# Keys transposed one group ahead, a first softmax left unnormalised, and edge logits in two buffers

## Chip, core and metric

The kernel runs on one core of a Trainium2 chip. The core has five engines that run their own instruction streams and wait for each other on semaphores: PE (TensorE, matrix products and transposes), DVE (VectorE), ACT (ScalarE), POOL (GpSimd, which here issues all gathers) and SP (SyncE, which issues most plain transfers). The metric is device time in microseconds (us) of one execution.

## What is computed

The reference takes 3125 nodes of 128 features and 53125 directed edges, sorted by destination, and computes two graph stages with residuals. The first is a typed attention; the second embeds the nodes and runs two attention convolutions with four heads, whose logits have a term per edge (`a_edge`) made from the edge's weight alone. Cut to what matters here:

```python
h = relu(layernorm(x))
scores = sum(Q[dst] * (K[src] @ W_edge[edge_type]), -1) / scale * mu[edge_type]
exp_s = exp(scores - seg_max[dst]);  seg_sum = segment_sum(exp_s, dst)
attn = exp_s / (seg_sum[dst] + 1e-10)
x = x + segment_sum(V[src] * attn[:, None], dst)
# second stage, for each of two layers g1, g2
tw = clip(tanh(relu(layernorm(w[:, None] @ ta_w1 + ta_b1)) @ ta_w2 + ta_b2), -3, 3)
a_edge = ((tw @ W_edge).reshape(-1, 4, 32) * att_edge).sum(-1)
loop_attr = segment_sum(tw, dst) / max(deg, 1)     # gives the self loop its a_edge
alpha = softmax over dst of leaky_relu(a_src[src] + a_dst[dst] + a_edge)
```

## The kernel before

**Tiling.** Edges are cut into 416 tiles of 128. Four tiles (512 edges) are a group, g = 0 to 103 (Q = 104), and four groups are a super-tile, s = 0 to 25 (NSUP = 26). For the softmax an edge array is laid out as 104 rows of 512 edges, one group a row, and a per-destination maximum or sum is a scan along each row (`tensor_tensor_scan` with the mask `cont`, 1 where the destination stays the same) plus a carry from row to row (`carry_over`, which needs two small PE transposes, done in `carried`).

**Stages.** (1) Set-up and a table of keys and values of every node and edge type, up to 130 us. (2) `walk1`, 130 to 683 us: scores of stage one, and edge logits for stage two. (3) The first softmax, 683 to 706 us. (4) `walk2`, 724 to 858 us: sums of weighted values. (5) The dense part of stage two. (6) Two attention layers, in which POOL gathers source rows one tile at a time (L605).

**walk1.** POOL gathers super-tile s into `kv_buf[s % 2]`, sixteen gathers of one tile each (L539), with one small instruction ahead of them (L528, "ticks"). Before it starts it waits until the keys of super-tile s-2 have been transposed (`kT`), its values stored to DRAM (`spill`) and the indices are there (`idx`, copied by DVE in the first group of super-tile s-2). PE does five things for a group: T (L932), four transposes of the gathered keys; m1 (L937), the first product of the edge branch; m3 (L913), the edge logits of the group before, from the tanh result of the group before; kq (L946), the products of keys and queries; m2 (L952), the second product of the edge branch. Their order in the program is T, m1, m3, kq, m2. ACT does for a group: the copy of the transposed keys (L680), a relu behind m1 (L684), and the tanh behind m2 (L688). DVE copies the edge logits (8 rows of 512) from PSUM to the buffer `aeb` (L1619) and reduces kq to scores (L1628). SP, for each super-tile: loads the rates that m1 reads (`rate_in`, L381), stores the values (L387) and stores `aeb` to DRAM (L394). There is one `aeb` for a super-tile, so that DVE's copy of the first group of the next one waits until SP's store has landed (`ae_out`).

At the end of the first two super-tiles DVE also works out where each node's edges begin (`rank_part`); its last part reads 24 indices through register loads (`borders`, L1185) in three batches of eight copies (L1648), ahead of the next super-tile's `idx` copy.

**First softmax.** DVE: running maximum, back from the ends (so every edge has its destination's maximum), subtract, `exp` on ACT, running sum, back from the ends again, add 1e-10, reciprocal, multiply. PE transposes the result back (L979), DVE copies it to `sc` (L1680, semaphore `sm0`), clears the accumulators (L1685) and builds one-hot matrices scaled by `sc`.

**Loads of stage four.** SP waits for `sm0` and then issues the load of all edge logits (L425, 1664 KB) and behind it the loads of four super-tiles of values (L433, 1 MB each); the next ones wait for PE (`sum`).

**walk2.** For each super-tile DVE makes twelve of the sixteen one-hots (L1692), ACT four, and PE does sixteen products that add into PSUM (L1006). Within the first six super-tiles DVE also sums the eight edge logits: scans before super-tile 3, the carry between 3 and 4, a copy into another order (L1704) between 4 and 5; SP stores that (L438) and POOL gathers each node's sums from it (L574, 25 gathers). After super-tile 5 DVE makes 24 further one-hots through register loads (L1710). At the end one instruction adds the sums to `x` (L1718).

## Time and profile before

| | |
|---|---|
| median of 3 runs | 2188.59 us (2185.55 to 2188.93) |
| profiled execution, its own time | 2192.94 us, span 2191.2 us |
| busy: PE / DVE / ACT / POOL | 1481.4 / 1406.7 / 667.0 / 1397.0 us |
| share of the chain that ended last: POOL / issue / PE / DVE / DMA / ACT | 51 / 19 / 15 / 7 / 6 / 2 % |
| granted TensorE clock, mean | 0.801 |

Busy times overlap, so no sum of them is the span. The chain that ended last follows, from the last instruction back, what released each step; its shares say which engine's work would have to become shorter. "Issue" is time in which an engine waited for nothing that the profile shows. Times in the rows are measured from the start of the span.

### The profile page before, as it was taken

Reading aid. Unit: us, or ns where it says so; the run is one execution under the profiler, and the core shown is the slowest. Engines: PE = TensorE matmul, PEld = TensorE weight load, DVE = VectorE, ACT = ScalarE, POOL = GpSimd, SP = SyncE. Lnnn points to the kernel's source line nnn. Section 1 sums busy time; section 2 is a strip of 40 time slices with the busy share of each in tenths; the row PEclk is TensorE's granted clock in tenths of the full one; section 3 lists DMA queues with packets and bytes.
Section 4 is the critical chain, followed back from the end, with each engine's and each line's share of the span. In section 5 each row is a group of like instructions: output and inputs, shape, how many; then the busy total and the mean of one; then the engine's idle time right before and its main releaser. Section 6 shows DMA issues by size and latency. Waiting matters only on the chain.

```text
span 2191.2 us, 33672 instructions
## 1 busy us (share of the span) xinstructions
PE 1481.4 (68%) x9668; PEld 1123.8 (51%) x9669; DVE 1406.7 (64%) x3899; ACT 667.0 (30%) x1007; POOL 1397.0 (64%) x1475
## 2 busy tenths in 40 slices
PE   5978888788784587756641688865656605888654
PEld 2634444344342586555541577755556504777553
DVE  5835433333336796659988777745689977777547
ACT  2323333333332453447750000000567601000004
POOL 1357777777775040067777777777577777777772
PEclk9989998989997798766655899987555557999875
DMA  4986555555453674035562422221255535222211
GB/s 119 376 283 167 160 165 165 147 170 167 145 171 95 216 246 165 1 116 139 139 150 61 139 53 53 54 52 32 72 154 138 144 77 165 53 54 54 53 42 31
DMA packets 154888, 272.86 MB, mean 125 GB/s; under 512 B 30673, under 2 KB 99050, under 8 KB 146207
## 3 DMA queue, kind: packets, MB, share of 16 engines
q1 hardware_dynamic: 100530, 153.17, 22.5%
q0 software_dynamic: 52544, 114.44, 19.6%
q10 hardware_dynamic: 1722, 4.07, 0.8%
q8 instruction: 53, 0.87, 0.2%
q14 instruction: 39, 0.32, 0.0%
HBM read 194.31 MB, written 77.24 MB: 124 GB/s over the span
## 4 chain that ended last, share of the span: by engine, by line
POOL 51%; issue 19%; PE 15%; DVE 7%; DMA 6%; ACT 2%; DVEq 0%; SPq 0%; POOLq 0%; ACTq 0%
POOL ring L605 37%; POOL ring L539 12%; PE ps L1006 4%; DMA ring<-kv_table,idx 2%; PE ps L884 2%; DMA v_spill<-ring 2%; POOL al L612 1%; PE ps L946 1%; PE ps L845 1%; PE ps L913 1%; PE ps L1067 1%; PE ps L887 1%; DMA ring<-v_spill 1%; PE ps L1057 1%; ACT node L739 1%
## 5 line engine op out<-in xcount | busy, mean ns | idle before, releaser
L605 POOL DMA_INDIRECT ring<-row_table,idx x832 | 812.3, 976 | 253.8 <-issue 252.5
L991 PE MATMUL ps<-ring,wk 128*128 128x128 f32 x3328 | 453.9, 293 | 168.2 <-DVE wk L1853 158.5
L991 PEld LDWEIGHTS ps<-ring,wk 128*128 128x128 f32 x3328 | 416.0, 202 | 205.9 <-issue 204.5
L539 POOL DMA_INDIRECT ring<-kv_table,idx x416 | 394.8, 949 | 128.9 <-issue 125.6
L1853 DVE TENSOR_SCALAR wk<-iota,relbT 128x256 f32<-128x256 f32 x832 | 276.0, 378 | 156.2 <-PE ps L991 154.8
L1107 PE MATMUL ps<-A,oh 128*128 128x100 bf16 x2496 | 208.0, 270 | 126.0 <-ACT oh L776 124.3
L1107 PEld LDWEIGHTS ps<-A,oh 128*128 128x128 bf16 x2496 | 187.4, 134 | 146.5 <-issue 125.1
L1619 DVE COPY ring<-ps 8x512 f32<-8x512 f32 x103 | 69.9, 679 | 241.3 <-PE ps L913 217.0
L946 PEld LDWEIGHTS ps<-ring 128*128 128x128 f32 x832 | 114.1, 213 | 101.5 <-issue 101.5
L1775 DVE TENSOR_REDUCE weights<-wk 128x800 f32 (+1 forms) x104 | 164.1, 1578 | 0.1
L584 POOL DMA_INDIRECT starts_d<-nst,starti x50 | 50.8, 1016 | 171.9 <-DVE nst L1393 160.4
L804 ACT ACTIVATE ps<-weights 128x512 f32<-128x512 f32 (+1 forms) x8 | 4.1, 516 | 502.4 <-DVE ring L1842 502.4
L688 ACT ACTIVATE ring<-ps,tacol 128x512 f32<-128x512 f32 x104 | 71.5, 687 | 253.6 <-PE ps L952 242.8
L774 ACT ACTIVATE oh<-src,ipart 128x1024 bf16<-128x1024 bf16 x104 | 119.3, 1147 | 84.6 <-DMA src<-lo_d 84.4
L1842 DVE TENSOR_TENSOR ring<-ring,ps 128x2048 f32<-128x2048 f32 x50 | 114.0, 2280 | 47.4 <-DMA ring<-row_table,idx 47.0
L1628 DVE SCALAR_TENSOR_TENSOR ps<-iota,relT,ps 128x128 f32<-128x128 f32 x416 | 120.8, 351 | 35.5 <-PE ps L946 35.5
L1790 DVE TENSOR_TENSOR wk<-ps,ohh 128x400 f32<-128x400 f32 x208 | 109.8, 569 | 42.2 <-PE ps L1107 28.2
L946 PE MATMUL ps<-ring 128*128 x832 | 135.2, 311 | 0.3 <-ACT ring L680 0.3
L1006 PE MATMUL ps<-ring 128*128 128x128 f32 x832 | 107.8, 294 | 39.0 <-DMA ring<-v_spill 19.9
L932 PEld LDWEIGHTS ps<-ident,ring 128*128 128x128 f32 x416 | 54.4, 151 | 154.3 <-issue 154.3
L932 PE MATMUL ps<-ident,ring 128*128 128x128 f32 x416 | 69.2, 293 | 88.8 <-DMA ring<-kv_table,idx 77.4
L913 PE MATMUL ps<-ring,Wm 128*8 128x512 f32 x208 | 118.4, 653 | 14.3 <-DVE ring L1619 4.9
(313 smaller groups left out, 2148.6 us busy)
## 6 DMA issues: line engine op xcount, KB each, us to landing
v_spill<-ring SPq DMA_DIRECT2D x26, 1024.0 KB, 5.7
ring<-v_spill SPq DMA_DIRECT2D x26, 1024.0 KB, 5.0
src<-lo_d SPq DMA_DIRECT2D x104, 256.0 KB
kv_table<-ring SPq DMA_DIRECT2D x16, 1024.0 KB, 4.5
ring<-row_table,idx POOLq DMA_INDIRECT x832, 2.6
kv_table<-node SPq DMA_DIRECT2D x8, 1024.0 KB, 5.4
ring<-kv_table,idx POOLq DMA_INDIRECT x440, 3.0
starts_d<-node SPq DMA_DIRECT2D x2, 1664.0 KB
```

What stands on the lines that cost most here:

```text
L539: pool.indirect_dma_start(kv_buf[h][:, j, :], None, kv_table, bass.IndirectOffsetOnAxis(ap=idx[:, h * SUP + j:h * SUP + j + 1], axis=0)).t ...
L605: pool.indirect_dma_start(rows[:, s, j, :], None, row_table[l], bass.IndirectOffsetOnAxis(ap=idx[:, s * SUP + j:s * SUP + j + 1], axis=0)) ...
L774: act.activation(oh16[h][:, :], src16[h][:, :], ACT.Abs, bias=ipart[:, 0:1]).then_inc(S("lo_abs"), 1)
L913: pe.matmul(bank(6)[0:H2, :], Wm[:, :, :].rearrange("p l h -> p (l h)"), tw[gg % 2], start=True, stop=True).then_inc(S("m3"), 1)
L932: t = pe.transpose(bank(gg % 2)[:, j * P:(j + 1) * P], kv_buf[h][:, gg % GPS * TPR + j, 0:P], ident[:, :])
L946: mm = pe.matmul(bank(2 + gg % 2)[:, j * P:(j + 1) * P], kTb[gg % 2][:, j * P:(j + 1) * P], QT[:, ds(w[gg % 2 * TPR + j], P)], start=True, ...
L991: mm = pe.matmul(acc[:, ds(block * P + half * P, P)], onehot[:, half * P:(half + 1) * P], row, start=False, stop=True, skip_group_check=True)
L1006: mm = pe.matmul(acc[:, ds(w[j % 8] * P, P)], onehots[k][:, j * P:(j + 1) * P], v_buf[k][:, j, :], start=False, stop=True, skip_group_chec ...
L1107: mm = pe.matmul(bank(2 * h + j // TPR)[:, j % TPR * NB * H:(j % TPR + 1) * NB * H], oh16[h][:, j * P:(j + 1) * P], A3[:, m, :], start=(m ...
L1628: s = v.scalar_tensor_tensor(G, iota[:, 0:P], relT[:, ds(g * TPR + j, 1)], G, ALU.is_equal, ALU.mult, accum_out=sc[:, ds(g * TPR + j, 1)])
L1775: v.tensor_reduce(aT[:, ds(u * UNIT, UNIT), 0:H], prod, AX.X, ALU.add).then_inc(S("asel"), 1)
L1853: i = v.tensor_scalar(wk2[pr % 2][:, j * 2 * P:(j + 1) * 2 * P], iota[:, :], relbT[:, t:t + 1], None, ALU.is_equal)
```

## The change

Three things are changed.

- In `walk1` PE transposes the keys of group g+1 between m3 and kq of group g (`turn_keys`); at a super-tile's last group this is the first group of the next one, with the wait for its gathers. ACT takes the keys of g+1 between the relu and the tanh of g.
- The softmax stops after `exp`: the one-hots carry the unnormalised weights, and the sum of the weights per destination is computed as a ninth row beside the eight edge logits (`raw9`, `sum9`), stored to a table of its own (`den_d`), gathered per node by POOL (25 more gathers into `den`) and applied as its reciprocal where the sums are added to `x`, now in 25 instructions of 128 columns. Seven of the eight scans of edge logits are moved: six into the softmax, in places where DVE waits for PE or ACT, one after the third super-tile of `walk2`.
- The edge logits have two buffers, by the parity of the super-tile. Their load is in two parts: 96 rows after the store of super-tile 23, ahead of SP's work for super-tile 25, and the last 8 rows at the end. The loads of the first two super-tiles of values are issued when the last keys are transposed, ahead of the last store of logits; the other four follow the second load of logits. The scans wait for both parts (`ae_in` at 32).

Cut to its core:

```diff
-        aeb = ring[0:H2, free1:free1 + GPS * ROW]
+        aeb = [ring[0:H2, a:a + GPS * ROW] for a in (free1, 12 * SUP * P // 2)]
...
+            EARLY = (NSUP - 2) * GPS
+            walk1(NSUP // 2 - 1, 0, False, True)
             for h in range(2):
-                walk1(NSUP // 2 - 1, h, False, True)
-            ae_store(NSUP - 1)
+                sp.wait_ge(S(f"ae_out{h}"), 16 * (NSUP // 2 - 1))
+            ae_load(0, EARLY)
+            walk1(NSUP // 2 - 1, 1, False, True)
+            sp.wait_ge(S("spill1"), 16 * NSUP // 2)
+            sp.wait_ge(S("kT"), Q)
+            for s in range(2):
+                load_v(s, s)
+            ae_store(NSUP - 1, 1)
...
-            sp.wait_ge(S("ae_out"), 16 * NSUP)
-            sp.wait_ge(S("sm0"), 1)
-            sp.dma_start(scan_tile(0, 2), aedge_d.rearrange("h (q c) -> q h c", c=ROW)).then_inc(S("ae_in"), 16)
-
             for h in range(2):
-                sp.wait_ge(S(f"spill{h}"), 16 * NSUP // 2)
...
+                sp.wait_ge(S(f"ae_out{h}"), 16 * NSUP // 2)
+            ae_load(EARLY, Q)
+
+            sp.wait_ge(S("spill0"), 16 * NSUP // 2)
+            sp.wait_ge(S("kq"), Q)
+            for s in range(2, 6):
                 load_v(s, s % 4)
...
+            for b in range(NB):
+                n = LAST if b == NB - 1 else P
+                pool.indirect_dma_start(den[0:n, b:b + 1], None, den_d,
+                                        bass.IndirectOffsetOnAxis(ap=endi[0:n, b:b + 1], axis=0)).then_inc(S("sums_in"), 16)
...
+            def turn_keys(i, gg, first, last):
+                h, g = gg // GPS, 2 * GPS * i + gg
+                if last and h == 1:
+                    pe.wait_ge(S(f"late{gg - GPS}"), 64)
+                elif gg % GPS == 0:
+                    pe.wait_ge(S(f"got{h}"), (i + 1) * 16 * SUP)
+                if not (first and gg < 2):
+                    pe.wait_ge(S("kT_sb"), g - 1)
+                for j in range(TPR):
+                    t = pe.transpose(bank(gg % 2)[:, j * P:(j + 1) * P],
+                                     kv_buf[h][:, gg % GPS * TPR + j, 0:P], ident[:, :])
+                t.then_inc(S("kT"), 1)
...
+            def edge_sums():
+
+                v.wait_ge(S("ae_in"), 32)
+                for h in range(H2 - 1):
+                    c.did(v.tensor_tensor_scan(sum9[:, h, :], cont[:, :], raw9[:, h, :], 0.0, *SUM))
+                    yield
...
-            v.wait_ge(S("exp"), 1)
-            running_sum(1, M, lambda h: X[:, 0, :])
-            from_ends(1, Z, lambda h: M[:, 0, :])
-            step(v.tensor_scalar(Z[:, 0, :], Z[:, 0, :], 1e-10, None, ALU.add))
-            step(v.reciprocal(Z[:, 0, :], Z[:, 0, :]))
-            v.tensor_tensor(X[:, 0, :], X[:, 0, :], Z[:, 0, :], ALU.mult).then_inc(S("attn"), 1)
...
+            v.wait_ge(S("sums_in"), 32 * NB)
+            step(v.tensor_scalar(den[:, :], den[:, :], 1e-10, None, ALU.add))
+            step(v.reciprocal(den[:, :], den[:, :]))
             v.wait_ge(S("sum"), NSUP + 1)
-            v.tensor_tensor(fl(nodes[0]), fl(nodes[0]), acc[:, 0:NW], ALU.add).then_inc(S("x1"), 1)
+            for b in range(NB):
+                i = v.scalar_tensor_tensor(nodes[0][:, b, :], acc[:, b * P:(b + 1) * P], den[:, b:b + 1], nodes[0][:, b, :], ALU.mult, ALU.add)
+                if b < NB - 1:
+                    c.did(i)
+            i.then_inc(S("x1"), 1)
```

**PE at the end of the second super-tile (groups 7 and 8).** Before: L932 is T, L937 m1, L913 m3, L946 kq, L952 m2, L960 and L961 belong to the node borders, and `got0` (L926) is the wait for the next super-tile's gathers.

```order
L937 MATMUL ps<-ring,lhs 128x512 [waits relu]
L913 MATMUL ps<-ring,Wm 8x512 [waits tanh,ae]
L946 ISA [waits score,kT_sb]
...
L952 MATMUL ps<-ring,taw 128x512 [waits tanh,relu]
L960 MATMUL ps<-startf,shift 128x25 [waits rank_dve]
L961 MATMUL ps<-startf,corner 128x24
L962 UNCONDITIONAL_BRANCH
L962 ISA
L926 ISA [waits rate_in0,got0]
L926 TENSOR_LOAD d
...
L932 MATMUL ps<-ident,ring 128x128 [waits kT_sb]
```

Now, with L967 for m1, L940 for m3, L951 for T, L980 for kq and L986 for m2:

```order
L967 MATMUL ps<-ring,lhs 128x512 [waits relu]
L940 MATMUL ps<-ring,Wm 8x512 [waits tanh,ae]
L951 MATMUL ps<-ident,ring 128x128 [waits kT_sb,got0]
L951 MATMUL ps<-ident,ring 128x128 x3
L980 ISA [waits score,kT_sb]
...
L986 MATMUL ps<-ring,taw 128x512 [waits tanh,relu]
L995 MATMUL ps<-startf,shift 128x25 [waits rank_dve]
L996 MATMUL ps<-startf,corner 128x24
L997 UNCONDITIONAL_BRANCH
L997 ISA
L962 ISA [waits rate_in0]
L962 TENSOR_LOAD d
```

T of group 8, with its wait, has moved ahead of kq and m2 of group 7; in every group T stands behind m3 instead of ahead of m1, and the register load (TENSOR_LOAD) stands ahead of m1.

**SP at the end of walk1.** Before, from super-tile 24 on: L381 loads rates, L387 stores values, L394 stores edge logits, L425 loads them all, L433 loads values.

```order
L381 DMA ring<-rate_d 18x1x2048 [waits m1]
L387 DMA v_spill<-ring 2048x1x128 [waits got0]
L394 DMA aedge_d<-ring 8x2048 [waits ae]
L381 DMA ring<-rate_d 18x1x2048 [waits m1]
L387 DMA v_spill<-ring 2048x1x128 [waits late2,late3,late1,late0]
L394 DMA aedge_d<-ring 8x2048 [waits ae] x2
L425 DMA node<-aedge_d 104x8x512 [waits sm0,ae_out]
L433 DMA ring<-v_spill 128x2048 [waits spill1,spill0]
```

Now (L387 rates, L393 values, L400 logits, L416 the loads of logits, L421 loads of values):

```order
L400 DMA aedge_d<-ring 8x2048 [waits ae]
L416 DMA node<-aedge_d 96x8x512 [waits ae_out1,ae_out0]
L387 DMA ring<-rate_d 18x1x2048 [waits m1]
L393 DMA v_spill<-ring 2048x1x128 [waits late2,late3,late1,late0]
L400 DMA aedge_d<-ring 8x2048 [waits ae]
L421 DMA ring<-v_spill 128x2048 [waits kT,spill1]
L421 DMA ring<-v_spill 128x2048
L400 DMA aedge_d<-ring 8x2048 [waits ae]
L416 DMA node<-aedge_d 8x8x512 [waits ae_out1,ae_out0]
L421 DMA ring<-v_spill 128x2048 [waits kq,spill0]
```

The large load of logits now stands ahead of the last rates, and two loads of values ahead of the last store of logits.

**DVE in the softmax.** Before, from the subtraction of the maximum (L1672) to the copy into `sc` (L1680):

```order
L1672 TENSOR_TENSOR node<-node 104x512 [waits dve]
L1194 SCALAR_TENSOR_TENSOR node<-cont,node 104x512 [waits exp]
...
L1172 SCALAR_TENSOR_TENSOR node<-pre,ps,node 104x512 [waits carB]
L1213 SCALAR_TENSOR_TENSOR node<-contn,node 104x512 [waits dve]
...
L1676 TENSOR_SCALAR node<-node 104x512 [waits dve]
L1677 RECIPROCAL node<-node 104x512 [waits dve]
L1678 TENSOR_TENSOR node<-node 104x512 [waits dve]
L1680 COPY sc<-ps 128x4x104 [waits wb]
```

Now, from the first scan (L1712) on:

```order
L1712 SCALAR_TENSOR_TENSOR node<-pen,node 104x512 [waits dve]
L1196 MEMSET carry 1x1
L1705 SCALAR_TENSOR_TENSOR node<-cont,node 104x512 [waits ae_in]
L1203 SCALAR_TENSOR_TENSOR carry<-rowf,ps 1x104 [waits carT]
L1705 SCALAR_TENSOR_TENSOR node<-cont,node 104x512
L1207 SCALAR_TENSOR_TENSOR node<-prepen,ps,node 104x512 [waits carB]
...
L1718 TENSOR_TENSOR node<-node 104x512 [waits dve]
L1705 SCALAR_TENSOR_TENSOR node<-cont,node 104x512 x2
L1722 COPY sc<-ps 128x4x104 [waits wb]
```

The second half of the softmax is gone, and six scans of edge logits (L1705) stand in the first half and behind it; the first of them carries the wait for the loaded logits.

## Rows read from the trace of the kernel before

**Rows 1.** Timeline (start us, us, instruction), POOL, the starts of super-tiles 3 and 4.

```profile
192.01 0.20 POOL L528 TENSOR_TENSOR ticks<-ticks 128x1 f32<-128x1 f32 x1
...
212.12 0.21 POOL L528 TENSOR_TENSOR ticks<-ticks 128x1 f32<-128x1 f32 x1
```

**Rows 2.** Timeline, one group of walk1 and the next m3.

```profile
654.68 0.60 PE L932 MATMUL ps<-ident,ring 128*128 128x128 f32 x4
...
655.21 0.38 PE L937 MATMUL ps<-ring,lhs 18*128 18x512 bf16 x1
...
655.71 1.02 PE L913 MATMUL ps<-ring,Wm 128*8 128x512 f32 x2
...
656.66 1.16 PE L946 MATMUL ps<-ring 128*128 x8
...
657.65 1.02 PE L952 MATMUL ps<-ring,taw 128*128 128x512 f32 x2
...
658.72 0.69 ACT L688 ACTIVATE ring<-ps,tacol 128x512 f32<-128x512 f32 x1 [2.08 <-PE ps L952]
...
659.55 1.02 PE L913 MATMUL ps<-ring,Wm 128*8 128x512 f32 x2
```

**Rows 3.** The instructions of line 926: duration in ns, min/median/max.

```profile
L926 PEldq TENSOR_LOAD <-d x52: 588/592/1833, 156.2 to 664.4; - x52
```

**Rows 4.** Timeline, PE: first transposes of super-tile 2, in brackets the idle time before.

```profile
194.72 1.11 PE L932 MATMUL ps<-ident,ring 128*128 128x128 f32 x4 [4.11 <-DMA ring<-kv_table,idx]
```

**Rows 5.** Timeline, the last two super-tiles of walk1.

```profile
645.96 0.31 SPq L394 DMA_DIRECT2D aedge_d<-ring  x1
...
650.17 0.68 DVE L1619 COPY ring<-ps 8x512 f32<-8x512 f32 x1 [2.60 <-DMA aedge_d<-ring]
...
666.19 0.60 PE L932 MATMUL ps<-ident,ring 128*128 128x128 f32 x4
...
670.12 0.68 DVE L1619 COPY ring<-ps 8x512 f32<-8x512 f32 x1 [7.21 <-DMA aedge_d<-ring]
...
679.10 1.02 PE L952 MATMUL ps<-ring,taw 128*128 128x512 f32 x2
```

**Rows 6.** Timeline: POOL's start of super-tile 2, kq of group 7, third border batch.

```profile
171.57 0.25 POOL L528 TENSOR_TENSOR ticks<-ticks 128x1 f32<-128x1 f32 x1 [1.78 <-PE ps L932]
...
188.13 1.16 PE L946 MATMUL ps<-ring 128*128 x8
...
200.07 0.96 DVE L1648 COPY idx<-kvT 128x1 int32 x8 [4.72 <-issue]
```

**Rows 7.** Timeline, DVE's eight scans behind the load of all edge logits.

```profile
720.29 9.03 DVE L1194 TENSOR_TENSOR_SCAN node<-cont,node 104x512 f32<-104x512 bf16 x8 [1.64 <-DMA node<-aedge_d]
```

**Rows 8.** The last chain in order of time (start us, us, what), softmax to walk2.

```profile
682.73 0.65 DVE node L1668
...
691.56 0.64 ACT node L697
...
704.80 0.90 DVE sc L1680
...
706.22 17.46 DMA ring<-v_spill
...
724.63 13.82 PE ps L1006 x96
```

**Rows 9.** The same chain, within walk2 and at its end.

```profile
739.92 4.76 DVE node L1172 x7
744.71 3.17 DVE ring L1692 x12
...
772.60 17.31 PE ps L1006 x128
...
857.71 3.50 DVE node L1718
```

**Rows 10.** The instructions of line 574: duration in ns, first and last start.

```profile
L574 POOL DMA_INDIRECT ncol<-ends_d,endi x25: 943/978/1577, 763.4 to 794.1; - x25
```

144 lines of the change are left out of this document (80 added, 64 removed).

## The prediction

> **What bounds the kernel now.** The shares of the last chain (table above) give POOL 51%: gathers in walk1 and in the two attention layers. The timeline of POOL shows why: super-tile follows super-tile every 20.11 us [rows 1], sixteen gathers back to back. In walk1 a faster PE or DVE therefore gains nothing by itself; what counts is whether POOL has to wait, and what is left once the last gather has landed. From there to the first sums of walk2 the chain runs through PE, DVE and one transfer of 17.46 us [rows 8], with POOL nearly idle. In the layers behind it nothing is changed; whatever is won or lost ahead of them moves the end by the same amount.
>
> The second thing to see is a loop inside one group of walk1 [rows 2]. m3 starts at 655.71, kq 0.95 later, m2 another 0.99 later, the tanh 1.07 after m2's start; it takes 0.69, and the next m3 starts 0.14 behind it, at 659.55: 3.84 us in all. T and m1 lie in the shadow of the tanh: T starts at 654.68 and m1 at 655.21, both between m2 and m3. So PE looks full, but its pace is a chain of latencies.
>
> **The change, part by part.**
>
> *Order of PE.* T, 0.53 us from its start to that of m1 [rows 2], goes from the tanh's shadow to between m3 and kq, into the loop. The period becomes 3.84 + 0.53 = 4.37 us, and PE idles some 0.7 us ahead of each m3. ACT's key copy, moved ahead of the tanh, is done before m2 is. A super-tile needs 4 x 4.37 = 17.5 us, still below POOL's 20.1. POOL may start super-tile s+2 when T of the last group of s is done. Gathers arrive 194.72 - 192.01 = 2.7 us behind the end of a super-tile's issue [rows 1, 4], of which 0.6 is a register load that now no longer stands ahead of T [rows 3]. T of the fourth group then ends 0.53 + 0.99 - 0.99 + 3 x 4.37 = 13.6 us later, POOL comes 20.1 - 2.1 = 18.0 later: 4.4 us to spare. Where PE starts at half clock (T takes 1.11 instead of 0.60 [rows 4, 2]) the first group costs about 3 us more, which leaves 1.4. Cost in the steady loop: 0.
>
> *The first two super-tiles.* kq and m2 of a super-tile's last group are now queued behind T of the next, that is, behind its gathers. For group 7 DVE's border work waits with them. kq(7) ended at 188.13 + 1.16 = 189.3 [rows 6]; now T(8) can start at 194.1, and at half clock T and kq take about 1.1 and 2, so it ends at 197.1, 7.8 us later. The borders ended at 200.07 + 0.96 = 201.0 [rows 6], so now at 208.8. Behind them DVE copies logits (0.68), m3(8) needs that, and T(11) ends 4.37 + 0.95 + 0.53 us after m3(8): 215.4. POOL wants it for super-tile 4 at 212.1 [rows 1]: a wait of 3.3 us on the bound. If the register loads (4.72 us for the third [rows 6]) are shorter, it is 0; if PE has fallen to half clock, 6. Against it, POOL's wait at super-tile 2 (1.78 us for T(3) [rows 6]) shrinks by about 1.2, since T(3) stands ahead of kq(2). I take **+2.1**, from -1.2 to +5.
>
> *The tail of walk1.* Before, m2(103), the last, started at 679.10; T(103) would have followed T(102) at 666.19 + 3.84 = 670.0, and m2(103) at 673.0, had DVE not waited for the single buffer (7.21 us idle, until 670.12) [rows 5]: 6.1 us, which the second buffer removes. But from the arrival of super-tile 24 the old order needed 7 x 3.84 + 2.97 us to m2(103) (T to m2 is 2.97 [rows 2]), and the new one needs 1.52 for kq and m2 of group 95, then 8 x 4.37 - 0.53: 29.9 + 6.1 against 36.0. The two cancel; the register load gives **-0.6**, from -4.8 (T in some other shadow, period unchanged) to +1.5 (half clock).
>
> *The early load of logits.* Its 96 rows are 12/13 of a load that was issued at 705.7 and let the scans start at 720.29 [rows 8, 7]: 14.6 us, gathers running beside it; so at most 13.5. SP issues it when the store of super-tile 23 has landed (such a store: 645.96 to 650.1, 4.2 us [rows 5]), at about 652.2; it waits there, with the rates of super-tile 25 queued behind it. The logits landed before the values issued behind them: 720.29, then PE at 724.63 [rows 7, 8]. If rates also come last, they are there at 652.2 + 12 + 1.5 = 665.7, while m1(100) is due at about 662.6. **+3.0**, from 0 (rates overtake it) to +5.2.
>
> *Softmax.* From DVE's copy of the scores (682.73) to the end of the copy into `sc` it took 23.0 us, of which 8.8 up to `exp` [rows 8]. The first half stays, with four scans of 1.13 [rows 7] put in, some 1.2 of them hidden in waits for PE: 3.3. Behind the subtraction two scans (2.3) cover `exp` and the transposes, and the copy takes 0.9: 15.4 in all. New is the wait for both loads in the first scan. DVE gets there at 684.6; the last store leaves at 682.7, lands 4.2 later, and a small load takes 3 more: 690, some 5.5 to 6 us of waiting, with the maximum's carry and `exp` queued behind it on DVE and everything else behind those. If the two loads of values issued 5 us before the store delay it, each adds up to 3.4. 15.4 + 6.0 - 23.0 = **-1.6**, from -3.6 to +5.
>
> *Values in time.* PE started walk2 18.9 us after `sc` (705.7 to 724.63 [rows 8]), because the loads were issued only then. Now DVE's sign (0.4), clearing 3328 columns (like 3200 in 3.50) and twelve one-hots (3.17) [rows 9] end the wait: 7.1 us. Three super-tiles of PE take 13.82 [rows 8], so the carry comes at +20.9 instead of +32.7; DVE is ready for it at +20.0. From there to the steady stream (34.1 us, to 772.60 [rows 9]) everything stays, but for a ninth row in the carry, 0.68 [rows 9]. **-11.1**, from -8 to -15 (DVE's register loads there vary).
>
> *Sums of their own.* The 25 further gathers, 1.28 us each [rows 10], make 64 us of POOL from about 753: done by 818, the products end near 846. Nothing waits as long as those 28 us are there. The final add was one instruction of 3.50 us; 25 instructions of 128 columns at 3.17 / 12 = 0.26 [rows 9] take 6.6: **+3.1**, from 0 to +4.5. The Trainium skill (VectorE: DVE Perf Modes, the section on the TRN2 errata) says that many small tiles pay a fixed cost per instruction, with (N + 151) / 0.96 ns for an fp32 operation; an estimate by it is 7.3 us for the 25, +3.8, and the row of one-hots comes near it.
>
> Sum: 2.1 - 0.6 + 3.0 - 1.6 - 11.1 + 3.1 = **-5.1 us**. Against the profiled execution, 2192.94, that is 2187.8; this one lies 4.35 above the median, 2188.59, to which the same difference gives **2183.5**.
>
> **Rivals.**
>
> 1. *The new stalls don't come*: short register loads, rates that overtake the large load. Then 2.1 and 3.0 fall away: 2178.4. For it: POOL's issue does not depend on SP, and two of the three border batches waited under 2 us. Against: values landed in order behind the logits.
> 2. *T costs nothing in the loop.* Only if the tanh did not release m3, which the constant 0.14 us speaks against. The tail gives 4.2 more, but the rates would be due 2.1 earlier: 2181.
> 3. *The wait for logits takes the place of the wait for values.* If the last store and the small load each land behind 2 MB of values and beside 24 gathers, DVE waits 13 us instead of 6: 2190.5. For it: loads in one queue landed in order here. The Trainium skill (DMA: Bandwidth & Descriptors, Queues, rings and completion order) says that each DMA engine takes the descriptors of one ring in order, but that completion isn't first in, first out; by it the small store waits behind its share of the values. Against: those leave 5 us ahead of it.
> 4. *Slower: POOL begins to wait for T in the steady loop.* The place is POOL's start of each super-tile; it decides when T of the fourth group comes over 1.4 us later than in a super-tile begun at half clock, which happens if the shorter idle gaps now inside each group keep PE at half clock for a second one. One us of waiting in each of 22 super-tiles gives 2205.5. Against: 4.4 us to spare at full clock, and less idle time ahead of each super-tile than before.
>
> **How the numbers follow.** A measurement of this kernel tells 0.2%, 4.4 us, from no change: the bounds are 2184.2 and 2193.0. Forecast 0.50, at 2183.5 with some 3 us to both sides, 0.28 of it faster and 0.22 the same; rival 1 0.15 and rival 2 0.08, faster; rival 3 0.15, the same; rival 4 0.12, slower. Faster 0.51, same 0.37, slower 0.12. The range 2175 to 2193 takes in the first four with their bounds and leaves out rival 4 and a little at the lower end.
>
> **What would show it.** Right: m3 follows m3 in 4.4 us; POOL's tick of super-tile 4 comes 3 us late and no later one does; PE waits for rates at group 100; DVE waits 6 us for the loaded logits in the softmax; PE starts walk2 7 us after `sc`. Wrong: a period of 3.8, POOL idle at each super-tile, PE still waiting for values, or DVE waiting for the 50 gathers at the end.

## The result, and the profile after

| | before | after |
|---|---|---|
| median of 16 runs each | 2188.9 us (2183.22 to 2193.38) | 2182.15 us (2178.44 to 2187.02) |
| ratio of the runs | | 0.9966, 95% interval 0.9957 to 0.9976 |
| profiled execution | 2192.94 us, span 2191.2 | 2178.87 us, span 2176.8 |
| busy: PE / DVE / ACT / POOL | 1481.4 / 1406.7 / 667.0 / 1397.0 | 1449.8 / 1402.4 / 674.7 / 1423.0 us |

By the ratio the changed kernel is 7.4 us faster (5.3 to 9.4), by the medians 6.8. The two profiled executions lie 14 us apart, twice as much, so the difference of the traces has to be cut into stretches first. The marks are the same instructions in both timelines; "forecast" is the sum of the prediction's terms for that stretch.

| stretch | before | after | difference | forecast |
|---|---|---|---|---|
| POOL's first tick to its tick of super-tile 4 | 82.54 | 85.51 | +2.97 | +2.1 |
| to the tick of super-tile 25 | 428.72 | 427.86 | -0.86 | 0 |
| to DVE's last copy of logits | 41.21 | 40.72 | -0.49 | -0.6 + 3.0 |
| to the end of the copy into `sc` | 23.63 | 21.12 | -2.51 | -1.6 |
| to the start of PE's steady stream | 66.92 | 56.45 | -10.47 | -11.1 |
| to the start of the final add | 85.11 | 84.13 | -0.98 | 0 |
| to the first statistics behind it | 4.48 | 7.55 | +3.07 | +3.1 |
| sum | 732.61 | 723.34 | -9.27 | -5.1 |

Behind the last mark, where both kernels run the same instructions, before needs 1329.0 us and after 1323.6. That is no effect of the change: the same stretch took 1323.0 to 1329.5 us in the twelve profiled executions below, the longest in one whose front was slowed. So 5.4 of the 14 us between the two traces are scatter.

The page's chain of work that ended last has turned over, too (section 4, after):

```profile
PE 31%; DVE 18%; POOL 17%; DMA 14%; issue 10%; ACT 8%; SPq 1%; DVEq 0%; POOLq 0%; ACTq 0%
```

POOL had 51% before, with which the prediction opens. Yet its gathers in the layers and its waits ahead of them are the same work, and in the traces of experiments 9 and 11, whose layers are the same too, POOL's share is 35% and 16%. That near ties between engines decide which way the chain goes would explain it, but isn't shown; its shares are no measure of a small change either way.

Timeline of POOL in the changed kernel: its first tick, then those of super-tiles 2, 4 and 25. Super-tile 2 is to be set beside [rows 6], super-tile 4 beside [rows 1].

```profile
129.84 0.30 POOL L546 TENSOR_TENSOR ticks<-ticks 128x1 f32<-128x1 f32 x1 [15.29 <-DMA kv_table<-ring]
...
170.12 0.20 POOL L546 TENSOR_TENSOR ticks<-ticks 128x1 f32<-128x1 f32 x1
...
215.35 0.20 POOL L546 TENSOR_TENSOR ticks<-ticks 128x1 f32<-128x1 f32 x1 [4.71 <-PE ps L951]
...
643.21 0.21 POOL L546 TENSOR_TENSOR ticks<-ticks 128x1 f32<-128x1 f32 x1
```

The 1.78 us of waiting at super-tile 2 are gone, and 4.71 us for T (L951) have come at super-tile 4. No later tick waits. Why so long, PE (and DVE's third border batch) between 192 and 215 us, after; matmuls of 1.87 us where the same ones take 1.02 are at the lower of TensorE's two clock levels (granted clock 0.50 from 206.6 to 211.0):

```profile
192.43 1.12 PE L951 MATMUL ps<-ident,ring 128*128 128x128 f32 x4 [3.43 <-DMA ring<-kv_table,idx]
193.33 1.92 PE L980 MATMUL ps<-ring 128*128 x8
...
204.69 0.95 DVE L1683 COPY idx<-kvT 128x1 int32 x8 [1.84 <-issue]
...
206.62 1.87 PE L940 MATMUL ps<-ring,Wm 128*8 128x512 f32 x2 [5.95 <-DVE ring L1654]
...
214.46 0.66 PE L951 MATMUL ps<-ident,ring 128*128 128x128 f32 x4
```

kq (L980) of group 7 stands behind T of group 8, the borders behind that kq, and m3 (L940) behind the borders, as forecast. After those 5.95 us of idling PE runs at half clock for a group, and T of group 11 ends at 214.46 + 0.66 = 215.1.

One group of walk1 in the steady loop (order now T, kq, m2, m1, m3), to set beside [rows 2]:

```profile
652.61 1.02 PE L940 MATMUL ps<-ring,Wm 128*8 128x512 f32 x2 [0.55 <-ACT ring L714]
...
653.56 0.66 PE L951 MATMUL ps<-ident,ring 128*128 128x128 f32 x4
...
654.05 1.06 PE L980 MATMUL ps<-ring 128*128 x8
...
654.94 1.02 PE L986 MATMUL ps<-ring,taw 128*128 128x512 f32 x2
...
656.83 1.02 PE L940 MATMUL ps<-ring,Wm 128*8 128x512 f32 x2 [0.55 <-ACT ring L714]
```

m3 follows m3 in 4.22 us, against 3.84 before: T costs 0.49 between m3 and kq, and PE idles 0.55 us ahead of each m3.

The tail of walk1 and the softmax, after (SP's rows are issues):

```profile
652.74 0.36 SPq L416 DMA_DIRECT2D node<-aedge_d  x1
653.14 0.77 SPq L387 DMA_DIRECT2D ring<-rate_d  x1
...
666.04 0.37 PE L967 MATMUL ps<-ring,lhs 18*128 18x512 bf16 x1 [1.62 <-DMA ring<-rate_d]
...
692.40 1.23 DVE L1705 TENSOR_TENSOR_SCAN node<-cont,node 104x512 f32<-104x512 bf16 x1 [5.89 <-DMA node<-aedge_d]
...
704.19 0.86 DVE L1722 COPY sc<-ps 128x416 f32<-128x416 f32 x1
...
712.88 13.12 PE L1039 MATMUL ps<-ring 128*128 128x128 f32 x96 [9.19 <-DVE ring L1734]
```

The wait for rates is there, and so is the wait for the last logits. How both came about, from the last chain in order of time: ahead of the rates SP waits 2.5 us for the store of super-tile 23, and the rates take 12.23 us to land; ahead of the scan the last store takes 2.50 us and the small load 5.17.

```profile
650.14 2.53 DMA aedge_d<-ring
...
653.14 12.23 DMA ring<-rate_d
...
684.64 2.50 DMA aedge_d<-ring
687.20 5.17 DMA node<-aedge_d
692.40 1.23 DVE node L1705
```

PE starts walk2 7.8 us behind `sc` (18.9 before, [rows 8]) and what it waits for is now DVE's one-hots. On to the end of walk2 (timeline), with 761.50 and 845.63 for the 772.60 and 857.71 of [rows 9]; and, from the question about line 596, the last gathers, for [rows 10]:

```profile
761.50 28.70 PE L1039 MATMUL ps<-ring 128*128 128x128 f32 x229 [9.96 <-DVE ring L1734]
...
845.63 6.55 DVE L1767 SCALAR_TENSOR_TENSOR node<-ps,den,node 128x128 f32<-128x128 f32 x25 [9.22 <-PE ps L1054]
...
853.18 4.93 DVE L1259 BATCH_NORM_STATS2 stats<-node 128x6 f32<-128x128 f32 x25
```
```profile
L596 POOL DMA_INDIRECT ncol<-ends_d,endi x25: 940/944/1577, 785.7 to 816.1; - x25
```

The 50 gathers are issued by 817, 28 us before their result is needed, and the final add takes 6.55 us where one instruction took 3.50. Yet PE waits 9.96 us ahead of its stream: in walk2 something other than the values is late.

### The profile page after: what moved, and what is told of

It reads as the page before. It is cut to its first block, busy times and chain, and to the rows that moved or that the text cites. A ratio compares the mean times of both kernels' runs of the same rounds, so it can differ in the third digit from the quotient of the medians.

```text
span 2176.8 us, 33743 instructions
## 1 busy us (share of the span) xinstructions
PE 1449.8 (67%) x9664; PEld 1102.0 (51%) x9665; DVE 1402.4 (64%) x3915; ACT 674.7 (31%) x1007; POOL 1423.0 (65%) x1501
## 4 chain that ended last, share of the span: by engine, by line
PE 31%; DVE 18%; POOL 17%; DMA 14%; issue 10%; ACT 8%; SPq 1%; DVEq 0%; POOLq 0%; ACTq 0%
PE ps L1024 12%; POOL ring L557 10%; DMA src<-lo_d 8%; POOL ring L627 6%; DVE ring L1894 4%; PE ps L1039 4%; ACT oh L801 3%; ACT oh L803 3%; PE ps L980 2%; DVE node L1229 2%; DVE wk L1905 2%; DMA ring<-kv_table,idx 2%; PE ps L940 2%; PE ps L911 2%; PE ps L951 2%
## 5 line engine op out<-in xcount | busy, mean ns | idle before, releaser
L1024 PEld LDWEIGHTS ps<-ring,wk 128*128 128x128 f32 x3328 | 411.2, 200 | 213.9 <-issue 212.9
L940 PE MATMUL ps<-ring,Wm 128*8 128x512 f32 x208 | 108.5, 603 | 59.2 <-ACT ring L714 53.2
L980 PE MATMUL ps<-ring 128*128 x832 | 124.3, 299 | 0.0
L951 PEld LDWEIGHTS ps<-ident,ring 128*128 128x128 f32 x416 | 48.6, 153 | 148.9 <-issue 114.8
L699 ACT ACTIVATE ring<-ps 128x512 f32<-128x512 f32 x104 | 62.1, 597 | 195.8 <-PE ps L951 190.5
L803 ACT ACTIVATE oh<-oh,ones 128x1024 bf16<-128x1024 bf16 x104 | 119.4, 1148 | 3.4
L1039 PEld LDWEIGHTS ps<-ring 128*128 128x128 f32 x832 | 100.6, 202 | 35.2 <-issue 34.2
```

Of the source, the lines that this page charges most:

```text
L803: act.activation(oh16[h][:, :], oh16[h][:, :], ACT.Relu, bias=ones[:, 0:1], scale=-1.0).then_inc(S("lo_oh"), 1)
L940: pe.matmul(bank(6)[0:H2, :], Wm[:, :, :].rearrange("p l h -> p (l h)"), tw[gg % 2], start=True, stop=True).then_inc(S("m3"), 1)
L980: mm = pe.matmul(bank(2 + gg % 2)[:, j * P:(j + 1) * P], kTb[gg % 2][:, j * P:(j + 1) * P], QT[:, ds(w[gg % 2 * TPR + j], P)], start=True, ...
L1024: mm = pe.matmul(acc[:, ds(block * P + half * P, P)], onehot[:, half * P:(half + 1) * P], row, start=False, stop=True, skip_group_check=True)
L1039: mm = pe.matmul(acc[:, ds(w[j % 8] * P, P)], onehots[k][:, j * P:(j + 1) * P], v_buf[k][:, j, :], start=False, stop=True, skip_group_chec ...
```

## The experiments

Ratios are against the kernel before, with 95% intervals; the changed kernel has 0.9966. Beside them stands a length from the trace, the **front**: from POOL's first tick to the start of the final add. It is 728.1 us before and 715.8 after, and leaves out the scattering part behind.

**1. Keys in their old place.** On PE (and ACT's key copy likewise ahead of its relu):

```diff
@@ PE walk1 @@
+                    turn_keys(i, gg, first, last)
                     if not (first and gg < 1):
                         pe.wait_ge(S("relu"), g)
                     pe.matmul(bank(4), lhs16[:, :], ...).then_inc(S("m1"), 1)
...
-                    if gg < 2 * GPS - 1:
-                        turn_keys(i, gg + 1, first, last)
-                    elif not last:
-                        turn_keys(i + 1, 0, False, False)
...
```

> The changed kernel with one part undone: T of a group stands again ahead of its own m1 on PE, and ACT's key copy ahead of its own relu. Theory (T ahead costs, in the loop period and at super-tile 4): m3 follows m3 in 3.84 us again instead of 4.2, POOL doesn't wait at super-tile 4 (it waits 4.71 us there in the changed kernel), and waits about 1.8 us at super-tile 2 as before. The whole comes 3 to 5 us below the changed kernel: 2177 to 2179. The gain in the tail is cut short, since rates of super-tile 25 land at about 664 whatever PE does, so m1 of group 100 waits some 5 us for them. Rival (T ahead is what keeps PE from waiting in the loop): the same as the changed kernel or 1 to 3 us above it, 2182 to 2185. A wait of POOL at super-tile 4 that stays would speak against T as its cause.

Ratio 0.9978 (0.9968 to 0.9988), front 715.2. T was the cause of the wait: the tick of super-tile 4 comes 82.0 us behind the first one without waiting (85.5 after), and super-tile 2 waits 1.29 us again. But of the 3.1 us won by the tick of super-tile 25 only 2.0 are left at the last copy of logits, and DVE's longer wait for the logits (7.06 us for 5.89) takes one more, since this row has grown out of the wait for rates:

```profile
648.69 0.77 SPq L387 DMA_DIRECT2D ring<-rate_d  x1
...
661.10 0.65 PE L949 MATMUL ps<-ident,ring 128*128 128x128 f32 x4 [4.30 <-DMA ring<-rate_d]
...
662.21 1.88 PE L938 MATMUL ps<-ring,Wm 128*8 128x512 f32 x2
```

The wait costs more than its 4.30 us. PE comes out of it at half clock (granted clock 0.55 in the next 4.4 us), and from T of group 100 to the last copy of logits it takes 20.3 us, where experiment 8, with the same order and no wait, takes 17.4.

So T ahead loses 3.5 us at the start, and undoing it alone gains 0.6 us of front and nothing in the times (the intervals of the two ratios overlap), because the rates and then the last logits bind.

**2. One buffer for the logits.**

```diff
-        aeb = [ring[0:H2, a:a + GPS * ROW] for a in (free1, 12 * SUP * P // 2)]
+        aeb = [ring[0:H2, a:a + GPS * ROW] for a in (free1, free1)]
...
-                            v.wait_ge(S(f"ae_out{gg // GPS}"), 16 * i)
+                            v.wait_ge(S(f"ae_out{1 - gg // GPS}"), 16 * (i + gg // GPS))
```

> The changed kernel with one part undone: one buffer for the edge logits, so DVE's copy of a super-tile's first logits waits for the store of the one before. Theory: a wait appears once only, at the copy for group 100 in the tail (7.21 us in the kernel before), since the store of super-tile 24's logits is queued behind the last spill. Here that store leaves at about 668.1 and the copy is due at 667.4, so DVE waits 5 to 7 us, and PE behind it may fall to half clock for a group, 2 to 3 us more: 5 to 9 us above the changed kernel, 2187 to 2191. Rival (the second buffer matters nowhere, since rates and T hold PE anyway): within 2 us, 2181 to 2184.

Ratio 0.9994 (0.9984 to 1.0004), front 716.5. Here time and trace disagree. In the trace the forecast wait isn't there; DVE's copies (line 1654) waited once for a store, 1.6 us in all (24.2 us before), and the copy for group 100 isn't it:

```profile
  PE ps L940: 146.9, 101
  DMA aedge_d<-ring: 1.6, 1
```
```profile
668.10 0.68 DVE L1654 COPY ring<-ps 8x512 f32<-8x512 f32 x1 [2.71 <-PE ps L940]
...
673.98 0.68 DVE L1654 COPY ring<-ps 8x512 f32<-8x512 f32 x1 [2.00 <-PE ps L940]
```

The store of super-tile 24 left at 668.80 and had landed when m3 of group 100 was done, at 673.9; the slower order of PE and the wait for rates hide it. By the ratios the second buffer is worth some 6 us, by this trace about 1. But the traced execution, 2181.93 us, is the second shortest of twelve (2181.69 to 2189.34), so the trace need not show what the longer ones wait for. That stays open.

**3. Late values.** All six loads wait for `sm0`:

```diff
-            sp.wait_ge(S("spill1"), 16 * NSUP // 2)
-            sp.wait_ge(S("kT"), Q)
-            for s in range(2):
-                load_v(s, s)
             ae_store(NSUP - 1, 1)
...
-            sp.wait_ge(S("spill0"), 16 * NSUP // 2)
-            sp.wait_ge(S("kq"), Q)
-            for s in range(2, 6):
+            sp.wait_ge(S("sm0"), 1)
+            for h in range(2):
+                sp.wait_ge(S(f"spill{h}"), 16 * NSUP // 2)
+            for s in range(6):
```

> The changed kernel with one part undone: all six loads of values wait for the end of the softmax, as before. Theory (values in time are the main gain): PE starts walk2 some 18.9 us after the copy into sc instead of 7.8, and the end comes 11 us later, 8 to 13: 2190 to 2195. Rival 3 of the prediction (the values that leave ahead of the last store of logits delay it and the small load): the wait of DVE in the softmax, 5.89 us, shrinks by 2 to 3 us here, which leaves 8 or 9 us: 2190 to 2191. If that wait stays 5.9, the values delay nothing.

Ratio 0.9991 (0.9981 to 1.0002), front 715.6, the changed kernel's own. SP issues the values only at 703.78, and PE doesn't wait for them:

```profile
703.78 18.31 SPq L421 DMA_DIRECT2D ring<-v_spill  x6
...
711.58 13.72 PE L1036 MATMUL ps<-ring 128*128 128x128 f32 x96 [9.18 <-DVE ring L1731]
```

This is again 7.83 us behind the end of `sc`. So what held PE back in the kernel before wasn't that its values were asked for late, but that they stood behind the load of all logits in SP's queue. DVE's wait for the last logits is 5.51 us, against 5.89: by these two traces values ahead of them cost 0.4 us, and experiments 2 and 7, which keep the values ahead, show 5.43, so it may be nothing. By the ratios this kernel is 5.5 us slower than the changed one all the same, so a second trace was taken:

> The kernel with late values (all six loads wait for the end of the softmax) once more, for a second trace: its first trace shows PE starting walk2 7.83 us after sc, with no wait for values, and the same start of the final add as in the changed kernel (845.6), but the median of its times lay 5 us above the changed kernel's, by the two ratios. If values sometimes land late, PE's start lies over 8 us behind sc here or a wait for values stands later in walk2, and the time is 2185 or more. If its start and the final add are as before, the 5 us lie in what no profile of it shows.

2176.98 us, PE again 7.83 us behind `sc`, front 712.3. It has no late values in either trace. Both are short executions, though: the first took 2179.87 us, the second shortest of twelve (2179.14 to 2189.24). The excess of its times, like that of experiment 2, is in no trace and stays unexplained, and what is said here of late values holds for the executions traced; the kernels of experiments 1 to 4 were timed together on one chip, against the same runs of before.

**4. The kernel before with early values only.**

```diff
+            sp.wait_ge(S("spill1"), 16 * NSUP // 2)
+            sp.wait_ge(S("kT"), Q)
+            for s in range(2):
+                load_v(s, s)
             ae_store(NSUP - 1)
+            sp.wait_ge(S("spill0"), 16 * NSUP // 2)
+            sp.wait_ge(S("kq"), Q)
+            for s in range(2, 4):
+                load_v(s, s)
...
-            for s in range(6):
+            for s in range(4, 6):
```

> The kernel before with one part added: the first four loads of values are issued early, two ahead of the last store of logits and two behind the last kq; the single load of all logits still waits for the end of the softmax. Theory: PE starts walk2 7 us after sc, but its carry after three super-tiles waits for DVE, which can start its nine scans only when the logits have landed, 14.6 us after sc in the kernel before (10 if the values no longer share the queue). The scans take 9.2 us, super-tile 3 of one-hots 3.1: the carry comes at +22 to +27 instead of +32.7, so 6 to 10 us are gained, not 11.8: 2179 to 2183. Rival (the values alone bring it all): carry at +20.9, 2177. Rival (they bring nothing by themselves, since the logits then arrive late): 2187 to 2189.

Ratio 0.9983 (0.9972 to 0.9993), front 719.8. PE starts 7.81 us behind `sc`; DVE's scans start 13.2 us behind it, against 14.6 before:

```profile
720.22 9.03 DVE L1199 TENSOR_TENSOR_SCAN node<-cont,node 104x512 f32<-104x512 bf16 x8 [0.27 <-DMA node<-aedge_d]
...
732.24 0.35 DVE L1174 TENSOR_TENSOR_SCAN carry<-rowf,ps 8x104 f32<-8x104 f32 x1
```

The carry starts 25.3 us behind the end of `sc` (32.9 before, 21.1 after), and from `sc` to the stream it takes 59.4 us: 7.5 of the 10.5 us come from values that don't stand behind the logits, the other 3.0 from the scans moved into the softmax, less what the ninth row adds behind them. Between `sc` and the carry DVE no longer waits, it works.

**5. Rates first.** In SP's super-tile 25 the early load of logits, with its wait for the store before it, goes behind the load of rates:

```diff
@@ walk1 of SP, behind the load of rates @@
                 if last and h == 1:
+                    for k in range(2):
+                        sp.wait_ge(S(f"ae_out{k}"), 16 * (NSUP // 2 - 1))
+                    ae_load(0, EARLY)
@@ and no longer ahead of it @@
-            for h in range(2):
-                sp.wait_ge(S(f"ae_out{h}"), 16 * (NSUP // 2 - 1))
-            ae_load(0, EARLY)
```

> The changed kernel with the early load of logits issued behind the load of rates of super-tile 25 instead of ahead of it. Theory (the load of logits delays the rates): PE no longer waits at m1 of group 100 (1.62 us there in the changed kernel, 1.74 and 0.80 in two relatives), m3 of group 100 comes some 1.1 us earlier, and so does everything behind it: 0.8 to 1.6 us less in the trace up to the first products, which is under what the times can tell: 2180 to 2183. Rival (the rates, an 18-row load from few partitions, take as long by themselves): the wait stays over 1 us. Second rival: the load of logits, now 0.9 us later, is not in by the softmax, and DVE's wait there grows above 5.9.

Ratio 0.9973 (0.9963 to 0.9983), front 712.3. m1 of group 100 starts without a wait at 661.03, 13.9 us behind the issue of its rates, and DVE's wait in the softmax stays at 6.02. But most of the 3.5 us of the front don't come from the edit: POOL waited 2.04 us at super-tile 4, since PE idled only 3.19 us ahead of its m3 and stayed at full clock (the second trace of experiment 3 shows the same: 3.11 and 2.00):

```profile
205.09 1.03 PE L940 MATMUL ps<-ring,Wm 128*8 128x512 f32 x2 [3.19 <-DVE ring L1654]
```

That m3 starts no earlier than in the changed kernel (76.5 us behind the first tick, 76.8 there). The idle time is shorter because the group ahead of it ran at half clock for longer (1.88 us for its m3, against 1.02). From the tick of super-tile 25 to the last copy of logits it is 40.35 us for 40.72. So the wait for rates cost the changed kernel 1.1 us at most.

**6. One load of all logits.**

```diff
-            ae_load(0, EARLY)
...
-            ae_load(EARLY, Q)
+            ae_load(0, Q)
...
-                v.wait_ge(S("ae_in"), 32)
+                v.wait_ge(S("ae_in"), 16)
```

> The changed kernel with the load of logits in one piece behind the last store instead of in two. Theory (the split is what lets the edge scans run inside the softmax): the whole load takes 12 to 15 us from its issue (14.5 in the kernel before, beside values), the small one 5.2; so DVE's wait at its first edge scan grows from 5.89 to 13 to 16 us, the wait of PE for rates (1.62) goes, and the end comes 6 to 9 us later than in the changed kernel: 2188 to 2191. Rival (the load is short once no values are queued ahead, and what took 14.5 us was sharing the queue): the wait grows by 3 us or less, 2182 to 2185.

Ratio 1.0022 (1.0013 to 1.0031), front 728.9, slower than the kernel before. The split is the part without which the rest loses:

```profile
706.21 1.22 DVE L1702 TENSOR_TENSOR_SCAN node<-cont,node 104x512 f32<-104x512 bf16 x1 [16.53 <-DMA node<-aedge_d]
```

Of the 13.1 us of front 10.6 are this wait, 2.8 lie between the tick of super-tile 25 and the last copy of logits, and the other stretches sum to -0.3. The 2.8 come from PE at half clock in the first groups of super-tile 24 (granted clock 0.52 from 645 to 655; 0.83 in experiment 7), which isn't tied to the edit.

**7. Borders late.**

```diff
@@ DVE walk2 @@
             walk2(5, 1)
-            for b in range(0, NB - 1, 8):
-                t = borders(b)
...
-            o.then_inc(S("over"), 1)
             with v.Fori(0, (NSUP - 6) // 4) as i:
                 for u in range(4):
                     walk2(4 * i + (6 + u), (6 + u) % 4)
+            for b in range(0, NB - 1, 8):
+                t = borders(b)
...
+            o.then_inc(S("over"), 1)
```

> The changed kernel with DVE's 24 border one-hots (three batches of a register load and eight instructions, 14.5 us of DVE from 742.9 to 757.4) moved from between super-tiles 5 and 6 of walk2 to behind the last one. Theory: after the softmax DVE is what bounds walk2 until its steady stream, not the values: PE waits 9.96 us for DVE's one-hots of super-tile 6 and starts the stream at 761.5. With the borders away the stream starts 10 to 14 us earlier, and the borders are hidden at the end, where PE has three super-tiles (24 us) left when DVE has finished: 2168 to 2172. Rival 1 (PE or ACT would be next at once): 4 to 8 us, 2174 to 2178. Rival 2 (the gathers of sums, done at about 818 whatever DVE does, or the borders at the end, become the bound): POOL or DVE is waited for at the final add, gain under 8.

Ratio 0.9958 (0.9944 to 0.9971), front 712.6. DVE has the one-hots of super-tile 6 ready some 15 us earlier behind `sc`, the borders at the end are hidden, and still the stream starts only 4.1 us sooner behind `sc`:

```profile
758.35 16.14 PE L1039 MATMUL ps<-ring 128*128 128x128 f32 x128 [4.54 <-issue]
```

A wait that the timeline puts down to "issue", after DVE and ACT are done, had to be something the profile doesn't tie to this row. The chain of the next kernel named it.

**8. Three edits: experiments 1, 5 and 7 together.**

> The changed kernel with three edits together: T back in the shadow of the tanh, rates of super-tile 25 ahead of the early load of logits, border one-hots behind the stream. Theory: POOL doesn't wait at super-tile 4 (3.6 us less at the tick of super-tile 25, as with T back alone), PE waits at most 1 us for rates at group 100 instead of some 5 (so the gain of T reaches the softmax, where it was cut to 1.4 us), and the stream starts 10 to 14 us earlier: 15 to 19 us in all below the changed kernel, 2163 to 2168. Rival (rates are late by themselves, since their load can't be issued before m1 of group 96 has freed the buffer and takes 12 us): T's gain stays at 1 to 2 us, 2168 to 2171. If the gathers of sums bind, the final add waits for POOL and it is 2170 or more.

Ratio 0.9910 (0.9897 to 0.9922), median 2168.29, front 704.2. Its last copy of logits comes 34.5 us behind the tick of super-tile 25, against 40.7: T in the shadow and rates in time are worth 10.4 us together up to there (1 and 5 alone 2.0 and 3.1, of the latter 2.7 at super-tile 4). Against experiment 1 the tail is 7.3 us shorter: the 4.30 us of waiting for rates, and 2.9 of half clock behind them. The rates were issued at 643.69, 5.3 us sooner after POOL's first tick than in experiment 1, and m1 of group 100 took them at 656.43 without a wait; in experiment 1 they needed until 661.1, 12.4 us from their issue, with the load of logits ahead. They may take as long alone; what made them leave late is that SP first waited for a store to land. The chain ahead of the stream:

```profile
732.35 15.85 DMA ring<-v_spill
748.20 1.14 issue
749.33 10.77 PE ps L1033 x75
```

Values of super-tile 6 stand in SP's program behind the two stores of the edge sums, which wait for DVE (issued at 731.23 and 731.61), and need 15.85 us from their own issue.

**9. A fourth edit: values of super-tiles 6 and 7 ahead of those stores.**

```diff
-            for s in range(2, 6):
+            for s in range(2, 8):
                 load_v(s, s % 4)
             sp.wait_ge(S("mae1"), 1)
...
```

> The version with three edits (T in the tanh's shadow, rates ahead of the early logits, borders behind the stream) and a fourth: SP issues the loads of values of super-tiles 6 and 7 ahead of its wait for the edge sums, not behind their two stores. In the version with three edits the chain shows 15.85 us from the issue of those loads (732.35) to their landing, and PE starts the stream at 749.33, while DVE and ACT have their one-hots of super-tile 6 ready by 747.5. Theory (the loads lie behind the stores of the edge sums, of which one writes 104 rows of 16 KB): the stream starts by 743 to 746, 3 to 6 us earlier, 2162 to 2166. Rival (the transfer itself is slow, whatever is ahead of it): the same start and 2168. Second rival: the stores, now behind two more loads, let the gathers of sums start late and the final add waits for them; they end at 807 and it starts at 834, so this would need 27 us.

Ratio 0.9898 (0.9879 to 0.9917), median 2165.99, front 698.2. PE goes from super-tile 5 into its stream with no gap:

```profile
737.81 21.43 PE L1035 MATMUL ps<-ring 128*128 128x128 f32 x160 [3.31 <-issue]
```

The values of super-tile 6 are issued at 717.51 here, 14.8 us earlier than in experiment 8, and with no store ahead of them. No run tells apart what the earlier issue and the free queue are each worth.

**10. Scans late**, in the changed kernel: the six scans leave the softmax and stand with the others.

```diff
-            carry_over(1, M, prepen[:, :], rowf[0:1, 1, :], -BIG, MAX, False, sums)
+            carry_over(1, M, prepen[:, :], rowf[0:1, 1, :], -BIG, MAX, False)
...
-            next(sums)
-            next(sums)
...
...
+            v.wait_ge(S("ae_out1"), 16 * NSUP // 2)
             v.wait_ge(S("sm0"), 1)
```

> The changed kernel with all edge scans behind the first three super-tiles of one-hots instead of five of them inside the softmax, so that DVE doesn't wait for the last logits there. Theory (from sc to the stream it is DVE's own work that counts, whatever PE's values do): the 5.89 us of waiting and some 3 us of scans leave the softmax, sc is ready 8 to 9 us earlier, but five scans, 5.7 us, come back between sc and the carry: 2 to 4 us less in all, 2178 to 2180. Rival (the scans inside the softmax are hidden and their wait costs nothing more): 0 to 3 us more, 2182 to 2185. If PE waits for values at its start, now at 704, they have become the bound.

Ratio 0.9958 (0.9944 to 0.9972), front 712.1. From the last copy of logits to `sc` it takes 12.1 us instead of 21.1, from `sc` to the stream 61.5 instead of 56.5: 4.0 us won. (They are six scans, not five.) The scans brought their wait for the last logits (5.89 us) into the softmax with them, and that cost more than hiding the scans there gained.

**11. All five edits.**

> The version with four edits and a fifth, all edge scans behind the first three super-tiles of one-hots, so that DVE's wait for the last logits (7.14 us in the version with four) leaves the softmax. Theory (DVE's own work counts up to the carry): as in the same edit of the changed kernel, where sc came some 9 us earlier after the last copy of logits and the carry 4 us, the final add starts 3 to 5 us earlier than in the version with four (827.4): 2161 to 2164. Rival (with the borders gone PE's own stream is the bound from its start, so an earlier start of PE, 8 us, counts in full): 2158 to 2160. Rival (the later carry only makes PE wait longer ahead of super-tile 3): 2165 to 2167.

Ratio 0.9895 (0.9871 to 0.9919), median 2162.82 of 4 runs, front 694.3: 3.9 us below experiment 9 in the trace, which the times can't tell. Both beat the kernel before by 1% and the changed one by 0.7%.

## Why the prediction was right, and where its steps were not

The time lies in the range and within the likeliest case's own 3 us (2183.5 forecast, 2182.15 measured), and "faster" was the likelier side. The trace gave -9.3 us up to the last mark where the terms sum to -5.1, the times -6.8 to -7.4; the 5.1 lies just below the interval of the ratio, 5.3 to 9.4. Part of the closeness is luck: the six stretches with a miss miss by 0.6 to 2.9 us, two up and four down, and in two steps, T of group 11 and the landing of the rates, errors cancel.

- **Order of PE**: right in kind, 4.22 us for 4.37, because kq and m2 also follow each other faster (0.89 for 0.99) and T costs 0.49 for 0.53. No wait in the steady loop, so rival 4 fell, and so did rival 2.
- **First two super-tiles**: +2.97 for +2.1. T of group 11 was forecast to end at 215.4 and ended at 215.1, but by two errors that cancel: the borders ended at 205.6, not 208.8, as the third register load took 1.84 us and not 4.72; and PE, idle for 5.95 us, dropped to half clock, so T of group 11 came 2.6 us later behind m3 of group 8 (8.5 us, where the forecast's periods give 5.85, as the trace of experiment 5 has it). I had written that as the upper bound only. Rival 1 fell here: its short register load came, and POOL waited all the same. The wait is the least stable term: 2.0 us in two traces with PE at full clock, 3.4 to 5.0 in the others with T ahead.
- **Tail**: -0.5 for +2.4, the largest miss in size. Eight groups at 4.22 for 4.37 give 1.2 us of it. Another 1.9 are the step for the rates, which cost 1.1 us and not 3.0: m1 took them at 666.0, near the forecast's 665.7, but was due at about 664.4, not 662.6. The times of that step leave out the shift which the term for the first two super-tiles brings: the store was issued at 650.1, not 648.0 (652.2 less 4.2), and m1 was due later with it. That the rates came at the forecast's time all the same is luck, as the store landed in 2.5 us for 4.2 and the rates in 12.2 for 13.5. That the load of logits delays them as a transfer, the step as I put it, isn't shown by any run; SP's wait for the store is (experiment 8). The 6.1 us for the second buffer, which I had counted, don't appear in the trace of experiment 2, where the order of PE hides the store; against the kernel before, with the old order, the row of 7.21 us stands.
- **Softmax**: -2.5 for -1.6. The wait for the last logits was 5.89 us for 5.5 to 6, though from other parts: 2.50 + 5.17, not 4.2 + 3. The term is better only because the scans hid in PE's latencies more fully than I allowed. Rival 3 fell: values ahead of the last logits cost 0.4 us at most, not 7. By the rule that the prediction cited beside it (the Trainium skill, DMA: Bandwidth & Descriptors, Queues, rings and completion order), each engine takes its ring's descriptors in order; with the values 8 us ahead of the store (676.5 and 684.6) they had left little in its way.
- **Values in time**: -10.5 for -11.1, with a wrong cause in the step "because the loads were issued only then". Values issued as late as before come in time once the load of all logits isn't ahead of them (both traces of experiment 3, whose times are longer for a reason that no trace shows). And 3.0 of the 10.5 us are the scans' (experiment 4), which the term names only as DVE being ready in time.
- **Sums of their own**: right, +3.07 for +3.1. The 25 instructions took 6.55 us for 6.6. The Trainium skill (VectorE: DVE Perf Modes, the section on the TRN2 errata) gives an estimate of 7.3, by its formula for an fp32 `tensor_tensor` add; that is 0.7 above the row, and the row decides. The gathers were done at 817 (forecast 818).
- Not forecast: 1.0 us less within the stream, whose share at half clock differs between the traces, and 0.9 less over 21 super-tiles of walk1. The first goes with the clock (granted 0.97 over the stream before, 0.98 after, and all of it within the first 32 us); the second has no cause shown. Neither is a step of mine.

## What to carry to other kernels

Ask of a late transfer what stands ahead of it, in its queue and in the program of the engine that issues it: here values were late behind the load of all logits and behind the stores of sums, and the rates behind a wait for a store. For the first, the traces of experiment 3 show that the order alone did it, since the values were issued no earlier; in the other two the transfer also left earlier, by 14.8 and 5.3 us, and no run parts the two. When a wait is removed, look for the one that stands a few us behind it, and for the clock behind that: with T back alone the last copy of logits came 2.0 us sooner, with the rates ahead as well 10.4. Compare two traces by stretches between common marks: the part that the change doesn't touch shows how far one trace can be trusted. And look where the traced execution lies among the times of its kernel before you ask it why the median moved.

## What was unexpected of the hardware

- The same m3 behind the borders took 1.87 and 1.88 us where PE had idled 5.95 and 5.61 us ahead of it (after and experiment 2; granted clock 0.50 and 0.65 in the 4.4 us behind), and 1.03 and 1.02 us where it had idled 3.19 and 3.11 us (experiment 5 and the second trace of 3; 1.00 in both). POOL's stall at super-tile 4 is 4.71 and 3.47 us in the first two, 2.04 and 2.00 in the others.
- A register load of DVE (24 borders in three batches) left DVE idle 4.3, 3.1 and 0.8 us in the middle of walk2 and 0.71, 0.84 and 0.81 us at its end, in experiment 7. What makes them shorter there wasn't tried.
- A load of 18 rows of rates (72 KB) took 11.4 to 12.2 us to land in the seven traces where PE waited for it, longer than the 7.8 us from the issue of the first values (1 MB each) to PE's start on them in experiment 3. In all seven the early load of logits had been issued 0.4 us ahead of it, so none shows what the load takes alone.
